# Row sums of an adjacency as TensorE products with a column of ones, quarter by quarter, and column sums shared by ScalarE and VectorE

## The chip, the cores and the metric

The kernel runs on the eight cores of one Trainium2 chip. Each core gets the whole input, does most of the work for itself, and writes two of the sixteen batches. The metric is the device time of the slowest core in microseconds (us).

## What is computed

The input is `x` (16 batches, 512 nodes, 128 features) and `adj` (512 x 512). Two graph layers follow each other, each with a residual and a layer norm behind it. The change concerns the degree of the nodes in the first layer:

```python
A_norm = A + jnp.eye(n)
deg = jnp.sum(A_norm, axis=0) + jnp.sum(A_norm, axis=1) - jnp.diagonal(A_norm)
dinv = jax.lax.rsqrt(deg)
A_hat = A_norm * dinv[:, None] * dinv[None, :]
agg = jnp.einsum('nm,bmd->bnd', A_hat, features)      # 16 batches
h = relu(batchnorm(agg.reshape(-1, d) @ W1.T + b1))   # statistics over all batches
out = batchnorm(h @ W2.T + b2)
...
# second layer: 8 Euler steps with the adjacency scaled by sigmoid(alpha), a small
# matrix w_eff and x0; only the two batches that the core owns are needed there
```

No batch can be aggregated before `deg` is there, and the first batch norm needs all sixteen batches.

## The kernel before

Everything is written by hand: each engine has its own program, and semaphores join them. `T = 4` quarters of the transposed adjacency, `A_T[:, t]` (128 partitions x 512), arrive by four transfers of 256 KB, with `adj_t_in[t]` for each. Every fp32 operand of a large product is split into a high part (type fp32r) and a low remainder (`_hi`, `_lo`), and a product is made of three TensorE passes: high by high, high by low, low by high.

The start of the program, ahead of the sixteen batches, is where the change lies:

- TensorE runs `wake_clock(5)`: five products of zeros, 512 columns wide, whose only use is to keep it busy. Then `r_power(0)` (one fp32 product for the small matrix of the second layer), `spread` (eight narrow products that lay the vector `c_n` out as a row in bank 3), four transposes of `A_sum` into bank 4, `r_power(1)`, again `wake_clock(5)`, six of eight `spread` products for `dinv`, `aggregate(0)` with twelve products of 512 columns, the last two `spread` products, and then batch after batch: `aggregate(b)`, `hidden(b - 1)`. `r_power(2)` stands behind `aggregate(1)`, `r_power(3)` behind `hidden(1)`.
- VectorE adds the four quarters up as they arrive (`A_sum`, line 651), evicts the powers of the small matrix (`r_powers(k)`, lines 644 and 645), takes `cs_dg` (line 660), reduces the transposed `A_sum` in bank 4 to the row sums `rs` (line 661), adds both to `deg` (line 662), takes the reciprocal of the root (line 663), and then makes `X_lo` of batch 1 (`x_low(1)`, line 667) and the four `Ah_lo[t]` (line 674).
- ScalarE makes all four column sums with the accumulating output of a copy (line 447), `X_hi` for batches 0 and 1 (`x_high`, line 442), `c_row`, the root (line 452), and the four `Ah_hi[t]` (line 456).
- GpSimd (POOL) makes the low parts of the powers (`r_low`, line 326), adds the identity to the diagonal blocks of `A_T` (line 339), which overwrites what the sums must have read, and splits `X_lo` of batch 0 between the second and the third of them (line 333).

An aggregated batch is scaled by VectorE (`ag`, line 698, which needs the row `dinv_row`), split by ScalarE (`ag_hi`) and VectorE (`ag_lo`, line 702), and enters `hidden`.

Of the kernel before, what the change touches and what calls it, by code (L numbers as in the profile page):

```python
# [17 lines left out]
F32 = mybir.dt.float32  # L18
# [6 lines left out]
P = 128  # L25
# [17 lines left out]
def gnn_core(nc, x, adj_t, adj, vectors, weights, out):  # L43
    B = x.shape[0]
    D = P
# [10 lines left out]
    with ExitStack() as ctx:  # L56
# [124 lines left out]
        def sem(name):  # L181
# [13 lines left out]

        A_sum_ready, A_tr, colsum_ready, eye_added, deg_ready, sd_ready, dinv_ready = (sem(n) for n in (
            "A_sum_ready", "A_tr", "colsum_ready", "eye_added", "deg_ready", "sd_ready", "dinv_ready"))
        Ah_hi_ready, Ah_ready, dinv_row_mm, dinv_row_ready = (sem(n) for n in (
# [34 lines left out]

        block = ctx.enter_context(nc.Block())

        def x_tile(b):
# [78 lines left out]
        def _(pool):  # L315
# [14 lines left out]
            for t in range(T):  # L330
                if t == 2:

                    pool.tensor_tensor(X_lo[:, 0], x_tile(0), X_hi[:, 0].bitcast(F32), ALU.subtract).wait_op(
                        X_hi_ready, 1, GE).then_inc(X0_split, 1)

                diag = A_T[:, t, t * P:(t + 1) * P]
                pool.wait_ge(colsum_ready, t + 1)
                pool.wait_ge(A_sum_ready, T - 1)
                pool.tensor_tensor(diag, diag, ident[:], ALU.add).then_inc(eye_added, 1)
            r_low(1)  # L340
            r_low(2)
# [91 lines left out]
        def _(act):  # L433
# [10 lines left out]

            for t in range(T):
                act.wait_ge(adj_t_in[t], 16)
                act.activation(sum_junk[:, t], A_T[:, t], ACT.Copy, accum_out=cs[:, t:t + 1]).then_inc(colsum_ready, 1)
            x_high(0)

            act.activation(c_row[:], bank[3], ACT.Copy).wait_op(c_row_mm, 1, GE).then_inc(c_row_ready, 1)  # L450
            x_high(1)
            act.activation(sd, deg, ACT.Sqrt).wait_op(deg_ready, 1, GE).then_inc(sd_ready, 1)

            act.wait_ge(dinv_ready, 1)
            for t in range(T):
                act.activation(Ah_hi[:, t], A_T[:, t], ACT.Copy, scale=dinv[:, t:t + 1]).wait_op(
                    eye_added, t + 1, GE).then_inc(Ah_hi_ready, 1)

            def agg_high(b):
# [158 lines left out]
        def _(dve):  # L618
# [28 lines left out]

            dve.wait_ge(adj_t_in[0], 16)
            for t in range(1, T):
                dve.wait_ge(adj_t_in[t], 16)  # L650
                added = dve.tensor_tensor(A_sum[:], A_T[:, 0] if t == 1 else A_sum[:], A_T[:, t],  # L651
                                          ALU.add).then_inc(A_sum_ready, 1)
                if t > 1:
                    added.wait_op(A_sum_ready, t - 1, GE)
                if t == 1:
                    dve.tensor_copy(R_pow[:, 0], ident[:])
            r_powers(0)

            dve.wait_ge(dve_link, constants_link)
            linked(dve.tensor_tensor(cs_dg, cs, dg1, ALU.subtract).wait_op(colsum_ready, T, GE))  # L660
            n = linked(dve.reduce_sum(rs, bank[4].rearrange("p (u q) -> p u q", u=T), AX.X).wait_op(A_tr, 1, GE))
            dve.tensor_tensor(deg, cs_dg, rs, ALU.add).wait_op(dve_link, n, GE).then_inc(deg_ready, 1)
            dve.reciprocal(dinv, sd).wait_op(sd_ready, 1, GE).then_inc(dinv_ready, 1)
            n = linked(dve.tensor_copy(dinv_hi, dinv).wait_op(dinv_ready, 1, GE))

            def x_low(b):
# [4 lines left out]
                dve_link, n, GE).then_inc(dinv_ready, 1)  # L671
            x_low(1)
# [4 lines left out]
            r_powers(1)  # L677
            dve.tensor_tensor(W1_lo[:], w1_raw, W1_hi[:].bitcast(F32), ALU.subtract).wait_op(
# [45 lines left out]
            for b in range(B - 1):  # L724
                agg_scale(b)
                if b >= 2:
                    z_stats(b - 2, 1)
                agg_low(b)
                if b >= 1:
                    z_stats(b - 1, 0)  # L730
                if b + 2 < B:
                    x_low(b + 2)
                if b == 0:
                    r_powers(2)
                    split_fb()
                if b == 2:
                    r_powers(3)
# [199 lines left out]
        def _(pe):  # L937
# [34 lines left out]
            def wake_clock(products):  # L972

                for _ in range(products):
                    pe.matmul(bank[0], ones[:], wake[:], start=True, stop=True)

            def aggregate(b):

                if b >= 2:

                    pe.wait_ge(ag32_ready, b - 1)
                if b == 0:
                    pe.wait_ge(X0_split, 1)
                for t in range(T):
                    k = slice(t * D, (t + 1) * D)
                    hi, lo = ((Ah_hi_ready, t + 1), (Ah_ready, t + 1)) if b == 0 else (
                        (X_split, b) if t == 0 else None, None)
                    last = split_mm(bank[b % 2], X_hi[:, b % 2, k], X_lo[:, b % 2, k], Ah_hi[:, t], Ah_lo[:, t],
                                    t == 0, t == T - 1, hi=hi, lo=lo, late="m")
                last.then_inc(agg_done, 1)  # L990

# [28 lines left out]
            def p_square(u, tiles=range(T)):  # L1020
# [12 lines left out]

            pe.wait_ge(A_sum_ready, T - 1)
            for u in range(T):
                last = pe.transpose(bank[4][:, u * P:(u + 1) * P], A_sum[:, u * P:(u + 1) * P], ident[:])
            last.then_inc(A_tr, 1)
            r_power(1)
            wake_clock(5)
            pe.wait_ge(dinv_ready, 2)  # L1040
            spread(bank[5], dinv_hi, dinv_lo, range(T - 1))
            aggregate(0)
            spread(bank[5], dinv_hi, dinv_lo, range(T - 1, T)).then_inc(dinv_row_mm, 1)
            for b in range(1, B):
                aggregate(b)
                if b == 1:
                    r_power(2)
                    pe.wait_ge(W_ready, FH)
# [5 lines left out]
                hidden(b - 1)  # L1054
                if b == 2:
                    r_power(3)
                if F_FROM <= b < F_FROM + 6:
# [208 lines left out]
```

## Time and profile before

| what | value |
|---|---|
| times of three runs | 187.5, 187.62, 185.86 us; median 187.5 |
| span of the profiled execution, slowest core (3) | 184.3 us |
| spans of the eight cores | 182.9 to 184.3 us |
| TensorE products, share of the span | 163.9 us, 89% |
| VectorE, ScalarE, GpSimd | 140.2, 95.8, 85.8 us |

The span runs from a core's first instruction to its last. The times of the runs hold what lies around it as well; the profiled execution's own time is not listed beside its span, so the span is set against the runs: the median lies 3.2 us above it, the fastest run 1.6 us. The first sixth of the span (to about 28 us) is the part that the change touches; behind it TensorE works through the batches.

### The profile page before, as it was taken

The numbers are of one execution on the slowest core, as the hardware profiler recorded it, in microseconds if no ns is written. First come the engines' busy times: TensorE is split into PE (matmuls) and PEld (weight loads), VectorE is DVE, ScalarE is ACT, GpSimd is POOL, SyncE is SP. The second block draws the span as 40 slices with busy tenths as digits, with TensorE's granted clock in tenths as the row PEclk, the third lists the DMA queues.
The fourth block names the chain that finished last, engine by engine and source line by source line (L and its number), as shares of the span: only waits on it lengthen the run. The fifth ranks groups of instructions, "written<-read, shape, count | busy, mean of one in ns | idle before, by whom it ended". The sixth has DMA issues, their size and how long they took to land.

```text
span 184.3 us, 2527 instructions; the slowest of 8 cores (182.9 to 184.3 us)
## 1 busy us (share of the span) xinstructions
PE 163.9 (89%) x831; PEld 134.0 (73%) x831; DVE 140.2 (76%) x278; ACT 95.8 (52%) x188; POOL 85.8 (47%) x120
## 2 busy tenths in 40 slices
PE   4659999999999999999079999899898999999990
PEld 3446868888888888886066766466667999999980
DVE  0189889998899979988977999997897822424674
ACT  2577335457755675550719999901666311111323
POOL 3042170200999999998970566337689100000001
PEclk9999999999999999999759999999999999999997
DMA  5798012212125000000000000000000000000003
GB/s 87 153 378 254 12 62 59 57 57 57 57 62 164 7 0 0 0 4 0 0 0 2 0 0 0 2 4 0 0 0 0 4 0 0 4 0 0 0 4 114
DMA packets 3900, 7.38 MB, mean 40 GB/s; under 512 B 432, under 2 KB 1072, under 8 KB 3760
## 3 DMA queue, kind: packets, MB, share of 16 engines
q1 hardware_dynamic: 3888, 7.22, 13.8%
q8 instruction: 7, 0.11, 0.3%
q14 instruction: 5, 0.04, 0.1%
HBM read 6.69 MB, written 0.52 MB: 39 GB/s over the span
## 4 chain that ended last, share of the span: by engine, by line
PE 56%; DVE 29%; ACT 6%; DMA 4%; issue 3%; SPq 0%; DVEq 0%; ACTq 0%
PE banks L945 50%; DMA A_T<-adj_t 4%; ACT zT L528 3%; DVE h_lo L790 3%; DVE st L768 3%; DVE h_hi L787 3%; PE banks L1089 2%; DVE x L840 1%; DVE small L760 1%; DVE Ah_lo L674 1%; DVE A_sum L651 1%; DVE ag_lo L702 1%; PE banks L1001 1%; DVE st_y L922 1%; ACT x_hi L572 1%
## 5 line engine op out<-in xcount | busy, mean ns | idle before, releaser
L945 PE MATMUL banks<-Ah_hi,X_hi 128*128 128x512 f32 x64 | 25.2, 393 | 0.0
L945 PE MATMUL banks<-Ah_lo,X_hi 128*128 128x512 f32 x64 | 25.0, 391 | 0.0
L945 PE MATMUL banks<-Ah_hi,X_lo 128*128 128x512 f32 x64 | 24.9, 389 | 0.0
L463 ACT ACTIVATE ag_hi<-ag 128x512 fp32r<-128x512 f32 x15 | 9.5, 635 | 25.6 <-DVE ag L698 25.6
L528 ACT ACTIVATE zT<-zT,small 128x1024 f32<-128x1024 f32 (+1 forms) x20 | 19.9, 1057 | 4.8 <-DVE small L762 4.8
L706 DVE BATCH_NORM_STATS2 st<-zT 128x6 f32<-128x512 f32 x28 | 19.0, 681 | 0.0
L594 ACT ACTIVATE V_hi<-V 128x256 fp32r<-128x256 f32 x16 | 6.4, 418 | 22.6 <-DVE V L891 22.6
L945 PE MATMUL banks<-V_hi,P_hi 128*128 128x256 f32 x64 | 18.1, 283 | 0.0
L945 PE MATMUL banks<-V_hi,P_lo 128*128 128x256 f32 x64 | 18.1, 283 | 0.0
L945 PE MATMUL banks<-V_lo,P_hi 128*128 128x256 f32 x64 | 18.1, 283 | 0.0
L429 POOL TENSOR_SCALAR y_out<-y_out,mv_y,rs_y 128x128 f32<-128x128 f32 x1 | 0.8, 787 | 37.2 <-DVE rs_y L924 37.2
L702 DVE TENSOR_TENSOR ag_lo<-ag,ag_hi 128x512 fp32r<-128x512 f32 x15 | 14.3, 953 | 4.1 <-ACT ag_hi L463 3.0
L470 ACT ACTIVATE zT<-banks 128x512 f32<-128x512 f32 x32 | 17.2, 591 | 0.0
L395 POOL TENSOR_TENSOR h_lo<-zT,h_hi 128x512 fp32r<-128x512 f32 x6 | 9.8, 1630 | 12.3 <-ACT h_hi L532 10.7
L891 DVE TENSOR_TENSOR V<-banks,ZB 128x256 f32<-128x256 f32 x12 | 4.9, 425 | 13.8 <-PE banks L945 13.8
L373 POOL TENSOR_TENSOR G<-G,g_tmp 128x384 f32<-128x384 f32 (+3 forms) x15 | 14.3, 975 | 0.7
L326 POOL TENSOR_TENSOR R_lo<-R_pow,R_hi 128x128 fp32r<-128x128 f32 (+2 forms) x4 | 3.4, 850 | 23.4 <-DVE R_hi L645 23.4
L945 PEld LDWEIGHTS banks<-Ah_lo,X_hi 128*128 128x128 f32 x64 | 12.0, 188 | 3.1 <-DVE Ah_lo L674 0.2
L363 POOL TENSOR_SCALAR g_tmp<-R_pow 128x128 f32<-128x128 f32 x36 | 13.5, 388 | 1.6
L945 PEld LDWEIGHTS banks<-Ah_hi,X_lo 128*128 128x128 f32 x64 | 12.0, 188 | 2.2
L945 PEld LDWEIGHTS banks<-Ah_hi,X_hi 128*128 128x128 f32 x64 | 12.0, 188 | 2.1
L945 PE MATMUL banks<-h_hi,W_hi 128*128 128x512 f32 x22 | 12.7, 575 | 0.0
(203 smaller groups left out, 484.2 us busy)
## 6 DMA issues: line engine op xcount, KB each, us to landing
X_ring<-x SPq DMA_DIRECT2D x14, 256.0 KB, 3.1
A_T<-adj_t SPq DMA_DIRECT2D x4, 256.0 KB, 7.2
A_n<-adj SPq DMA_DIRECT2D x1, 1024.0 KB, 10.5
X_own<-x SPq DMA_DIRECT2D x2, 256.0 KB, 3.9
out<-y_out SPq DMA_DIRECT2D x4, 128.0 KB, 1.8
raw<-weights SPq DMA_DIRECT2D x1, 320.0 KB, 8.7
vec<-vectors SPq DMA_DIRECT2D x1, 73.5 KB, 4.0
```

Source lines behind the costliest of these rows:

```text
L363: scaled = pool.tensor_scalar(g_tmp[:, g_slot(k)], R_pow[:, m], coef, 1.0, ALU.mult, ALU.mult)
L373: added = pool.tensor_tensor(G_32[:, slots], G_32[:, slots], g_tmp[:, slots], ALU.add).wait_op(pool_link, link, GE)
L395: pool.tensor_tensor(h_lo[j % SLOTS][:, 2], zT[:, 1, 2 * j + 1], h_hi[j % SLOTS][:, 2].bitcast(F32), ALU.subtract).wait_op(h_hi1, n + 1, G ...
L463: act.activation(ag_hi[:, b % 2], ag_32[:, b % 2], ACT.Copy).wait_op(ag32_ready, b + 1, GE).then_inc(ag_hi_ready, 1)
L470: act.activation(zT[:, f, b], z_bank(b, f), ACT.Copy).wait_op(z_done, FH * b + f + 1, GE).then_inc(z_stored, 1)
L528: act.activation(z, z, ACT.Relu, bias=t1[:, f:f + 1], scale=s1[:, f:f + 1]).then_inc(h_ready, 1)
L594: act.activation(V_hi[:, i % 2, t], V_32[:, t], ACT.Copy).wait_op(V_sum, T * i + t + 1, GE).then_inc(V_hi_ready, 1)
L702: dve.tensor_tensor(ag_lo[:, b % 2], ag_32[:, b % 2], ag_hi[:, b % 2].bitcast(F32), ALU.subtract).wait_op(ag_hi_ready, b + 1, GE).then_inc ...
L706: return dve.bn_stats(st1[:, f, b], zT[:, f, b]).wait_op(z_stored, FH * b + f + 1, GE)
L768: dve.bn_stats(st2[:, 2 * j + e], o_bank(j, e)).wait_op(o_done, 2 * j + e + 1, GE).then_inc(o_read, 1)
L787: dve.tensor_copy(hi, z).wait_op(h_ready, relu_count(j, 0, 2), GE).then_inc(h_hi0, 1)
L945: done = pe.matmul(dst, w, m, start=begin, stop=end, skip_group_check=shared)
```

## The change

The sum of the quarters, `A_sum`, and its four transposes are gone. Instead TensorE multiplies each quarter with one column of ones: `row_sums(t)` has four products, each with a block `A_T[:, t, u]` as the stationary operand and one column as the moving one, which add up over `t` in the first four columns of bank 4. Both operands are plain fp32. Column sums of quarters 0 and 2 stay on ScalarE, those of 1 and 3 go to a reduction on VectorE. The rest is order: the powers of the small matrix are moved forward by one step each, `X_hi` and `X_lo` of batch 1 are moved behind the splits of the adjacency, `wake_clock(5)` becomes `wake_clock(2)` and `wake_clock(4)`, and `aggregate(0)` takes its passes in another order, with the `spread` products of `dinv` between its tiles.

```diff
+            def row_sums(t):
+                pe.wait_ge(adj_t_in[t], 16)
+                for u in range(T):
+                    last = pe.matmul(bank[4][:, u:u + 1], A_T[:, t, u * P:(u + 1) * P], ones[:, 0:1].bitcast(F32),
+                                     start=t == 0 and u == 0,
+                                     stop=t == T - 1, skip_group_check=True)
+                last.then_inc(rowsum_mm, 1)
...
-            pe.wait_ge(A_sum_ready, T - 1)
-            for u in range(T):
-                last = pe.transpose(bank[4][:, u * P:(u + 1) * P], A_sum[:, u * P:(u + 1) * P], ident[:])
-            last.then_inc(A_tr, 1)
+            row_sums(0)
             r_power(1)
-            wake_clock(5)
-            pe.wait_ge(dinv_ready, 2)
-            spread(bank[5], dinv_hi, dinv_lo, range(T - 1))
-            aggregate(0)
-            spread(bank[5], dinv_hi, dinv_lo, range(T - 1, T)).then_inc(dinv_row_mm, 1)
+            row_sums(1)
+            wake_clock(2)
+            row_sums(2)
+            row_sums(3)
+            r_power(2)
+            wake_clock(4)
+            pe.wait_ge(X_hi_ready, 1)
+            for t in range(T):
+                aggregate_tile(0, t)
+                if t == 0:
+                    pe.wait_ge(dinv_ready, 2)
+                last = spread(bank[5], dinv_hi, dinv_lo, range(t, t + 1))
+            last.then_inc(dinv_row_mm, 1)
...
+            def column_sums(t):
                 dve.wait_ge(adj_t_in[t], 16)
+                dve.reduce_sum(cs[:, t:t + 1], A_T[:, t], AX.X).then_inc(colsum_dve, 1)
...
-            n = linked(dve.reduce_sum(rs, bank[4].rearrange("p (u q) -> p u q", u=T), AX.X).wait_op(A_tr, 1, GE))
-            dve.tensor_tensor(deg, cs_dg, rs, ALU.add).wait_op(dve_link, n, GE).then_inc(deg_ready, 1)
+            dve.tensor_tensor(deg, cs_dg, bank[4][:, 0:T], ALU.add).wait_op(rowsum_mm, T, GE).then_inc(deg_ready, 1)
+            n_rs = linked(dve.tensor_copy(rs, bank[4][:, 0:T]))
```

On GpSimd, `X_lo` of batch 0 moves from in front of the third diagonal block to in front of the fourth, and `r_low(1)` takes its old place; each block now waits for its own column sum and row sums.

TensorE's program between the `spread` of `c_n` and the first aggregation, before (names left of a comma are moving operands, `R_hi` rows are a power, `node` rows a `spread`):

```order
L1036 MATMUL banks<-ident,A_sum 128x128 x4
L945 MATMUL banks<-R_hi 128x128
L945 MATMUL banks<-R_lo,R_hi 128x128
L945 MATMUL banks<-R_hi,R_lo 128x128
L975 MATMUL banks<-wake,ones 128x512 x5
L968 MATMUL banks<-R_hi,node_hi 128x128
L969 MATMUL banks<-R_hi,node_lo 128x128
```

The same place in the changed kernel:

```order
L1049 MATMUL banks<-ones,A_T 128x1 x4
L950 MATMUL banks<-R_hi 128x128
L950 MATMUL banks<-R_lo,R_hi 128x128
L950 MATMUL banks<-R_hi,R_lo 128x128
L1049 MATMUL banks<-ones,A_T 128x1 x4
L980 MATMUL banks<-wake,ones 128x512 x2
L1049 MATMUL banks<-ones,A_T 128x1 x8
L950 MATMUL banks<-R_hi 128x256
L950 MATMUL banks<-R_lo,R_hi 128x256
L950 MATMUL banks<-R_hi,R_lo 128x256
L980 MATMUL banks<-wake,ones 128x512 x4
L987 MATMUL banks<-Ah_hi,X_hi 128x512
```

Four transposes became sixteen one-column products, a second power and six in place of five wide products of zeros stand ahead of the first aggregation, and the `spread` of `dinv` went behind it.

VectorE's program from the last column sum to the first scaled batch, before (`small` holds the short vectors):

```order
L660 TENSOR_TENSOR small<-small 128x4
L661 TENSOR_REDUCE small<-banks 128x4
L662 TENSOR_TENSOR small<-small 128x4
L663 RECIPROCAL small<-small 128x4
L664 CAST node_hi<-small 128x4
L670 TENSOR_TENSOR node_lo<-small,node_hi 128x4
L667 TENSOR_TENSOR X_lo<-X_ring,X_hi 128x512
L674 SCALAR_TENSOR_TENSOR Ah_lo<-A_T,small,Ah_hi 128x512 x4
L644 TENSOR_SCALAR R_pow<-banks 128x128
L645 TENSOR_SCALAR R_hi<-banks 128x128
```

The same place in the changed kernel:

```order
L656 TENSOR_REDUCE small<-A_T 128x1
L666 TENSOR_TENSOR small<-small 128x4
L668 TENSOR_TENSOR small<-small,banks 128x4
L669 COPY small<-banks 128x4
L670 RECIPROCAL small<-small 128x4
L671 CAST node_hi<-small 128x4
L677 TENSOR_TENSOR node_lo<-small,node_hi 128x4
L680 SCALAR_TENSOR_TENSOR Ah_lo<-A_T,small,Ah_hi 128x512 x4
L674 TENSOR_TENSOR X_lo<-X_ring,X_hi 128x512
L649 TENSOR_SCALAR R_pow<-banks 128x256
L650 TENSOR_SCALAR R_hi<-banks 128x256
```

The reduction of bank 4 left the chain to `deg`, the addition now reads bank 4 itself, and the split of batch 1 and a wider power stand behind the `Ah_lo` rows.

## Rows read from the trace of the kernel before

**Rows 1.** The page's line of TensorE's granted clock, 40 equal slices, in tenths
```profile
PEclk9999999999999999999759999999999999999997
```
**Rows 2.** Spans of the cores, with mean granted clock
```profile
core 0: 182.9 us, clock 0.976
...
core 3: 184.3 us, clock 0.975
```
**Rows 3.** Chain of waits, core 3: start us, us, what
```profile
27.79 32.34 PE banks L945 x144
```
**Rows 4.** Timeline of core 3 (start us, us, engine, line): TensorE's first narrow products
```profile
6.13 0.50 PEld L954 LDWEIGHTS banks<-vec,wTd 128*128 128x128 f32 x2 [1.81 <-DVE wTd L632]
...
6.72 0.33 PEld L969 LDWEIGHTS banks<-R_hi,node_lo 128*128 128x128 f32 x1
...
8.00 0.33 PEld L969 LDWEIGHTS banks<-R_hi,node_lo 128*128 128x128 f32 x1
8.11 0.41 PE L969 MATMUL banks<-R_hi,node_lo 128*128 128x128 f32 x1
```
**Rows 5.** Timeline of core 3, two successive weight loads late in the span
```profile
135.15 0.19 PEld L1125 LDWEIGHTS banks<-PT_hi,x_hi 128*128 128x128 f32 x1
135.26 0.19 PEld L1127 LDWEIGHTS banks<-PT_lo,x_hi 128*128 128x128 f32 x1
```
**Rows 6.** Weight loads of the four transposes: ns min/median/max, first and last start
```profile
L1036 PEld LDWEIGHTS banks<-ident,A_sum x4: 182/227/230, 11.4 to 11.9; 128*128 128x128 f32 x4
```
**Rows 7.** Timeline of core 3, TensorE around the first aggregation
```profile
13.02 2.20 PE L975 MATMUL banks<-wake,ones 128*128 128x512 f32 x5
...
16.23 0.44 PE L945 MATMUL banks<-Ah_hi,X_hi 128*128 128x512 f32 x1
...
18.90 0.40 PE L945 MATMUL banks<-Ah_lo,X_hi 128*128 128x512 f32 x1
...
19.30 0.45 PE L945 MATMUL banks<-Ah_hi,X_hi 128*128 128x512 f32 x1
```
**Rows 8.** Timeline of core 3, the chain to the degree and the splits
```profile
11.64 0.15 DVE L660 TENSOR_TENSOR small<-small 128x4 f32<-128x4 f32 x1
...
13.06 1.26 POOL L333 TENSOR_TENSOR X_lo<-X_ring,X_hi 128x512 fp32r<-128x512 f32 x1
13.32 1.03 DVE L662 TENSOR_TENSOR small<-small 128x4 f32<-128x4 f32 x1
...
14.89 2.57 ACT L456 ACTIVATE Ah_hi<-A_T,small 128x512 fp32r<-128x512 f32 x4 [0.30 <-DVE small L663]
...
15.31 0.68 DVE L667 TENSOR_TENSOR X_lo<-X_ring,X_hi 128x512 fp32r<-128x512 f32 x1
...
15.91 2.73 DVE L674 SCALAR_TENSOR_TENSOR Ah_lo<-A_T,small,Ah_hi 128x512 fp32r<-128x512 f32 x4
```
**Rows 9.** Timeline of core 3, VectorE beside a long GpSimd row
```profile
45.74 5.95 POOL L351 TENSOR_TENSOR Pn_lo<-Pn,Pn_hi 128x512 fp32r<-128x512 f32 x4 [10.76 <-ACT Pn_hi L485]
...
50.47 0.68 DVE L698 TENSOR_TENSOR ag<-banks,dinv_row 128x512 f32<-128x512 f32 x1
```
**Rows 10.** Timeline of core 3, TensorE from the second to the fourth batch
```profile
22.08 0.28 PE L945 MATMUL banks<-R_hi 128*128 128x256 f32 x1
...
27.79 0.50 PE L945 MATMUL banks<-ag_lo,W_hi 128*128 128x512 f32 x1 [0.36 <-DVE ag_lo L702]
...
29.52 0.39 PE L945 MATMUL banks<-Ah_hi,X_hi 128*128 128x512 f32 x1
```
**Rows 11.** Timeline of core 0, TensorE: last `spread` product, start of the second aggregation
```profile
8.90 0.41 PE L969 MATMUL banks<-R_hi,node_lo 128*128 128x128 f32 x1
...
17.63 0.45 PE L945 MATMUL banks<-Ah_hi,X_hi 128*128 128x512 f32 x1
```
**Rows 12.** Timeline of core 6, TensorE: wide products of zeros and a narrow one behind
```profile
11.21 2.44 PE L975 MATMUL banks<-wake,ones 128*128 128x512 f32 x5
...
14.80 0.28 PE L969 MATMUL banks<-R_hi,node_lo 128*128 128x128 f32 x1
```

More of the change, by code:

```diff
@@ L331, in _ @@
                 if t == 2:
+                    r_low(1)
+                if t == T - 1:
                     pool.tensor_tensor(X_lo[:, 0], x_tile(0), X_hi[:, 0].bitcast(F32), ALU.subtract).wait_op(
@@ L336, in _ @@
                 diag = A_T[:, t, t * P:(t + 1) * P]
-                pool.wait_ge(colsum_ready, t + 1)
-                pool.wait_ge(A_sum_ready, T - 1)
+                pool.wait_ge(*colsum(t))
+                pool.wait_ge(rowsum_mm, t + 1)
                 pool.tensor_tensor(diag, diag, ident[:], ALU.add).then_inc(eye_added, 1)
-            r_low(1)
             r_low(2)
@@ L442, in x_high @@
                 act.activation(X_hi[:, b % 2], x_tile(b), ACT.Copy).then_inc(X_hi_ready, 1)
-            for t in range(T):
+            for t in range(0, T, 2):
                 act.wait_ge(adj_t_in[t], 16)
-                act.activation(sum_junk[:, t], A_T[:, t], ACT.Copy, accum_out=cs[:, t:t + 1]).then_inc(colsum_ready, 1)
+                act.activation(sum_junk[:, t], A_T[:, t], ACT.Copy, accum_out=cs[:, t:t + 1]).then_inc(colsum_act, 1)
+                if t == 0:
+                    act.activation(c_row[:], bank[3], ACT.Copy).wait_op(c_row_mm, 1, GE).then_inc(c_row_ready, 1)
             x_high(0)
-            act.activation(c_row[:], bank[3], ACT.Copy).wait_op(c_row_mm, 1, GE).then_inc(c_row_ready, 1)
-            x_high(1)
             act.activation(sd, deg, ACT.Sqrt).wait_op(deg_ready, 1, GE).then_inc(sd_ready, 1)
@@ L457, in _ @@
                     eye_added, t + 1, GE).then_inc(Ah_hi_ready, 1)
+            x_high(1)
             def agg_high(b):
@@ L975, in wake_clock, with aggregate_tile @@
                     pe.matmul(bank[0], ones[:], wake[:], start=True, stop=True)
+            def aggregate_tile(b, t):
+                k = slice(t * D, (t + 1) * D)
+                if b == 0:
+                    pe.matmul(bank[0], X_hi[:, 0, k], Ah_hi[:, t], start=t == 0, stop=False).wait_op(
+                        Ah_hi_ready, t + 1, GE)
+                    pe.matmul(bank[0], X_hi[:, 0, k], Ah_lo[:, t], start=False, stop=False).wait_op(
+                        Ah_ready, t + 1, GE)
+                    last = pe.matmul(bank[0], X_lo[:, 0, k], Ah_hi[:, t], start=False, stop=t == T - 1)
+                    if t == 0:
+                        last.wait_op(X0_split, 1, GE)
+                else:
+                    last = split_mm(bank[b % 2], X_hi[:, b % 2, k], X_lo[:, b % 2, k], Ah_hi[:, t], Ah_lo[:, t],
+                                    t == 0, t == T - 1, hi=None if t else (X_hi_ready, b + 1),
+                                    lo=None if t else (X_split, b))
+                if t == T - 1:
+                    last.then_inc(agg_done, 1)
             def aggregate(b):
@@ L981, in aggregate @@
                     pe.wait_ge(ag32_ready, b - 1)
-                if b == 0:
-                    pe.wait_ge(X0_split, 1)
                 for t in range(T):
[L985 to L990, printed above, removed]
+                    aggregate_tile(b, t)
             def hidden(b):
@@ L1046, in _ @@
                 if b == 1:
-                    r_power(2)
+                    r_power(3)
                     pe.wait_ge(W_ready, FH)
```

36 lines of the change are left out of this document (16 added, 20 removed).

## The prediction

> **What bounds the kernel now.** I read the spans of the cores first, then the chain of waits, then the timeline of the start on each engine, and last the same stretch on other cores.
>
> The slowest core is 3, with 184.3 us; the fastest, core 0, has 182.9 [rows 2]. In the chain of waits the reader is to see where it settles on TensorE: from 27.79 us one piece of 144 products takes 32.34 us [rows 3], which is 0.225 us a product, some of them narrower than 512 columns. From there on TensorE paces the batches, and what comes behind them follows. So a change at the start is worth what it moves the start of the fourth batch's aggregation, 29.52 us on core 3 [rows 10], and no more.
>
> Ahead of that the start is a chain across engines. On core 3 the column sums are in hand at 11.64, the degree is done at 13.32 + 1.03 = 14.35, ScalarE begins `Ah_hi` at 14.89, the last `Ah_lo` ends at 15.91 + 2.73 = 18.64 [rows 8]. TensorE begins `aggregate(0)` at 16.23 and `aggregate(1)` at 19.30 [rows 7].
>
> The second thing to see is TensorE's pace. In its first stretch, weight loads of 128 columns follow each other by (8.00 - 6.72) / 6 = 0.213 us [rows 4]; late in the span two follow by 0.11 [rows 5]. The page's line of the granted clock reads nine tenths or more in both places [rows 1], so the level is read from the pace: 1.2 GHz at the start, 2.4 GHz later. The rise comes behind the wide products of zeros: five of them take 2.20 us on core 3, so it fell into them [rows 7], while core 6 needs 2.44 for its five and runs a narrow product fast only at 14.80, 3.6 us after the first wide one began [rows 12]. The narrow products before did not bring it.
>
> **What is removed.** Three additions of quarters, four transposes and the reduction of bank 4 leave the chain. The addition for `deg` took 1.03 us where one as small took 0.15, and it stood beside GpSimd's split from 13.06 to 14.32 [rows 8]. The new addition reads bank 4. Another addition with an operand in a bank took its usual 0.68 in the middle of GpSimd's work at 50.47 [rows 9], so I take 0.15 and keep 1.03 as the bound. The Trainium skill (SBUF — State Buffer, section "SBUF: two separate sides") says that GpSimd and a VectorE instruction with two SBUF inputs lock each other out for a whole instruction; by that rule the new addition, with one SBUF input, is free. The rows agree; with 1.03 the sum below would be about 0.4 us longer.
>
> **What is added on TensorE.** This is the step that decides. `row_sums(t)` has four fp32 products with a new stationary block each. The one fp32 product at the start shows as two weight loads [rows 4], so a quarter has eight. With one moving column a product takes next to nothing, and the pace is that of the loads. An fp32r load with a long queue behind it follows the last by 0.213 at the low level [rows 4], although its product starts only 0.11 later (8.00 to 8.11); late in the span the next load also waits 0.11 [rows 5]. So I take the load itself as 0.213: 8 x 0.213 = 1.71 us for a quarter, 6.8 for four.
>
> The lower bound is half of it. The transposes' loads show 0.227 us where those of the `spread` show 0.33 [rows 6, 4], 0.1 less, so a load that goes through in one pass may exist. The Trainium skill (TensorE: Matmul & The Clock Gate, section "LDWEIGHTS (loading the stationary operand)") puts a load at its columns over 1.2 GHz, which for 128 columns is an estimate of 107 ns. At the low level the rows show twice that, and they decide; with the page's figure the four quarters would take 3.4 us, which is the second rival.
>
> **The sum, core 3.** The next load after 8.00 can start at 8.21. From there, at the low level:
> - `row_sums(0)` 1.71, `r_power(1)` 3 x 0.213 = 0.64, `row_sums(1)` 1.71: 12.27.
> - `wake_clock(2)`: 2.20 / 5 = 0.44 each, 0.88: 13.15.
> - `row_sums(2)` and `(3)`, 3.42: 16.57.
>
> The last product starts 0.11 after its load and shows 0.41 [rows 4], so the sums are read at about 16.9, and `deg` is done at 17.05: 2.7 later than before, although three steps left the chain. `Ah_hi` begins at 14.89 + 2.7 = 17.59. Four take 2.57 and overlap, the first is done at 18.3. `Ah_lo` no longer has `X_lo` of batch 1 ahead of it and runs from 18.3 to 21.03.
>
> TensorE meanwhile runs `r_power(2)`, 0.64, and `wake_clock(4)`, 1.76, to 18.97, and begins `aggregate(0)` there. The rise comes 2 to 3.6 us after wide products begin at 16.57; I take 2.8, 19.4. One aggregation product at the low level fits before, 0.43. Eleven are left, 2.48, and four pairs of `spread` products at 0.17 each (19.30 - 18.90 - 0.225 [rows 7]), 0.68. So `aggregate(1)` begins at 22.6, 3.3 later than before.
>
> Part of it comes back. From `aggregate(1)` to the fourth aggregation before are 10.22 us; the products in it without `r_power(2)` are 12 + 6 + 12 + 6 + 3 = 39, 8.78 us. `r_power(2)`, 0.34 (three of 256 columns from 22.08 [rows 10]), is now paid ahead, and 1.1 us were waits, the last for `ag_lo` at 27.79 [rows 10]. VectorE gains 22.6 - 21.03 against 19.30 - 18.64, 0.9 us, on TensorE. That about pays for the `X_lo` of 0.68 [rows 8] and the wider powers that moved behind `Ah_lo`, so I take the waits as gone and keep 0 as the bound. The fourth aggregation begins at 22.6 + 8.8 = 31.4: 1.9 later, 186.2 us.
>
> **The other cores.** Before, the last quarter to arrive set the start. In the sum, TensorE's own queue does, and that starts with the `spread`, whose last product begins at 8.90 on core 0 and 8.11 on core 3 [rows 11, 4]. Core 0 thus comes 0.8 later to `aggregate(1)`: 23.4, against its own 17.63 [rows 11]. That is 5.8 later, less 1.44 regained: 182.9 + 4.3 = 187.2, the slowest core. Against 184.3 this is +2.9 us, and on the median of the runs 187.5 + 2.9 = **190.4 us**.
>
> Moved steps that I cost at nothing: the column sums (ScalarE and VectorE have them ready before 13 us, TensorE's sums come at 16.9); `r_low(1)` and the split on GpSimd (done by about 17 while TensorE is at `r_power(2)` and the zeros; were GpSimd later, `aggregate(0)` would wait for `X0_split` at its third pass); and `x_high(1)` behind `Ah_hi` (0.6 of ScalarE, needed at 22.6).
>
> **The rivals.**
> 1. The clock rises during the row sums, since TensorE no longer pauses. For it: there is no gap from 6.13 on. Against it: narrow products on core 6 did not bring it. At the earliest, 3.6 us after 6.13, the first quarter runs slow and the rest at half the price: 9.92 + 0.32 + 3 x 0.86 + 0.44 = 13.26. `deg` is done at 13.7, 0.65 earlier; `Ah_hi` is there at 14.95, and `aggregate(1)` begins at 14.95 + 12 x 0.225 + 0.68 = 18.3. That is 1.0 early on core 3, but 1.5 late on core 0 (19.1). With 0.34 regained there, core 0 ends at about 184.1, so the time is 187.3; a later rise goes up from there, to 189.
> 2. One-pass loads at 0.107: the queue is done at 13.17, the zeros at 15.57, the rise at 16.0, and `aggregate(1)` begins at 16.0 + 2.48 + 0.68 = 19.1 on core 3 and 19.9 on core 0, which ends at 182.9 + 2.3 - 0.34 = 184.9: 188.1.
> 3. The other side: both of these at once, so that TensorE is never late. Then the degree follows the last column sum: from 11.64, done at about 12.0, 2.35 earlier, and `aggregate(1)` begins at 16.7, 2.65 earlier. The power and the `X_lo` behind `Ah_lo` take back about 0.6 before the fourth aggregation: 185.5, faster. It decides from a quarter's row sums under about 0.6 us.
>
> **How the numbers follow.** The forecast has 0.58, the rivals 0.20, 0.13 and 0.09 in this order. The forecast's own range takes the rise at 2 or 3.6, the waits regained or not, and core 3 or core 0 as the slowest: 188.9 to 191.9. Rivals 1 and 2 lie between 187 and 189. For 8 in 10 the range goes from 186.3 to 191.9. It leaves out rival 3 and some tails. About 1% (1.9 us) is what a measurement of this kernel can tell from no change. Faster by over that: 0.11 (rival 3 and a little of the others). Within: 0.40 (rivals 1 and 2, the low end of the forecast). Slower: 0.49.
>
> **What would show it.** In the profile after: eight weight loads a quarter, 0.21 us apart; the addition for `deg` at about 17 and 0.15 long; five to six us of row sums and powers without a gap on TensorE; `aggregate(1)` at 22 to 23.5 us; no wait at the third pass of `hidden(1)`. Loads 0.11 apart or less in the row sums would make the forecast wrong, and so would an `Ah_hi` that begins before 15 us.

## The result

The changed kernel takes 190.66 us (median of four runs, 190.43 to 190.84), the kernel before 187.11 in the four runs beside it (185.86 to 187.62): a ratio of 1.0153, with a 95% interval of 1.0117 to 1.0189. It is slower, by about as much as forecast (190.4). That the forecast comes within 0.3 us is luck: the queue of row sums in it holds, but three other terms are off by 1 to 2 us each and nearly cancel. The experiments below take them apart. Some executions of a program on eight cores run at a lower clock on a die; they are left out of all numbers here.

The page after has the slowest core at 189.1 us, its run at 190.6. The spans of the cores, as in [rows 2]:

```profile
core 3: 187.5 us, clock 0.981
...
core 6: 189.1 us, clock 0.984
```

The chain of waits of core 6 (start us, us, what), which answers to [rows 3] and runs through the start:

```profile
8.60 1.60 PE banks L1049 x8
...
13.61 3.21 PE banks L1049 x16
...
29.67 1.24 DVE b_hi L696
31.43 0.61 DVE ag L705
32.06 0.64 ACT ag_hi L468
32.74 58.45 PE banks L950 x258
```

The reader is to see two things. From 6.2 to 28 us the chain never leaves TensorE: the products with ones (line 1049) are on it with 6.4 us (1.60 twice and 3.21), where the chain before went through VectorE and the arrival of a quarter. The degree itself isn't on it: `aggregate(0)` begins when TensorE is through with its own queue. And from 28 to 32.7 the chain lies on VectorE and ScalarE; only then does the long TensorE piece begin.

TensorE's timeline on core 6 answers to [rows 4, 7, 10] (start us, us, engine, line, and the idle time before in brackets):

```profile
8.29 1.83 PEld L1049 LDWEIGHTS banks<-ones,A_T 128*128 128x128 f32 x8
8.39 1.81 PE L1049 MATMUL banks<-ones,A_T 128*128 128x1 f32 x8
...
9.99 0.33 PEld L950 LDWEIGHTS banks<-R_hi 128*128 128x128 f32 x1
10.06 0.45 PE L950 MATMUL banks<-R_hi 128*128 128x128 f32 x1
...
13.41 3.41 PE L1049 MATMUL banks<-ones,A_T 128*128 128x1 f32 x16
16.68 0.56 PE L950 MATMUL banks<-R_hi 128*128 128x256 f32 x1
...
19.17 0.63 PE L987 MATMUL banks<-Ah_hi,X_hi 128*128 128x512 f32 x1
...
22.86 0.40 PE L989 MATMUL banks<-Ah_lo,X_hi 128*128 128x512 f32 x1
...
24.40 0.45 PE L950 MATMUL banks<-Ah_hi,X_hi 128*128 128x512 f32 x1
...
32.74 0.50 PE L950 MATMUL banks<-ag_hi,W_hi 128*128 128x512 f32 x1 [0.62 <-ACT ag_hi L468]
...
34.52 0.40 PE L950 MATMUL banks<-Ah_hi,X_hi 128*128 128x512 f32 x1
```

Four products show as eight weight loads (PEld) and eight product records (PE). The load behind them begins 9.99 - 8.29 = 1.70 us later, which is 0.213 us a load; from product to product a quarter takes 10.06 - 8.39 = 1.67 us. At 16.68 TensorE goes on to `r_power(2)`. `aggregate(0)` begins at 19.17, its products are fast (0.40 in place of 0.63) only from about 22.5, `aggregate(1)` begins at 24.40 and the fourth aggregation at 34.52, where it was 29.52 on the slowest core before [rows 10].

The other engines of core 6, in the same columns, as in [rows 8]:

```profile
15.67 1.27 POOL L338 TENSOR_TENSOR X_lo<-X_ring,X_hi 128x512 fp32r<-128x512 f32 x1
...
16.85 0.16 DVE L668 TENSOR_TENSOR small<-small,banks 128x4 f32<-128x4 f32 x1 [4.52 <-PE banks L1049]
...
17.55 2.56 ACT L460 ACTIVATE Ah_hi<-A_T,small 128x512 fp32r<-128x512 f32 x4 [0.30 <-DVE small L670]
...
18.31 2.74 DVE L680 SCALAR_TENSOR_TENSOR Ah_lo<-A_T,small,Ah_hi 128x512 fp32r<-128x512 f32 x4 [0.45 <-ACT Ah_hi L460]
...
29.52 1.29 POOL L329 TENSOR_TENSOR R_lo<-R_pow,R_hi 128x512 fp32r<-128x512 f32 x1 [3.24 <-DVE R_hi L650]
29.67 1.23 DVE L696 CAST b_hi<-b 128x128 fp32r<-128x128 f32 x1
...
31.34 0.68 DVE L705 TENSOR_TENSOR ag<-banks,dinv_row 128x512 f32<-128x512 f32 x1
```

VectorE had been waiting with the column sums for 4.52 us when TensorE's sums came: the column sums, which the change also moved, cost nothing.

### The profile page after: what moved, and what is told of

The parts are those of the page before. It is cut to its first block, busy times and chain, and to the rows that moved or that the text cites. A ratio compares the mean times of both kernels' runs of the same rounds, so it can differ in the third digit from the quotient of the medians.

```text
span 189.1 us, 2581 instructions; the slowest of 8 cores (187.5 to 189.1 us)
## 1 busy us (share of the span) xinstructions
PE 171.7 (91%) x860; PEld 142.1 (75%) x860; DVE 137.6 (73%) x277; ACT 94.7 (50%) x184; POOL 85.9 (45%) x120
## 4 chain that ended last, share of the span: by engine, by line
PE 65%; DVE 23%; ACT 6%; issue 2%; DMA 2%; SPq 0%; DVEq 0%; ACTq 0%
PE banks L950 52%; ACT zT L533 3%; PE banks L1049 3%; DVE h_lo L795 3%; DVE h_hi L792 3%; DVE st L773 3%; DMA vec<-vectors 2%; PE banks L1118 1%; PE banks L980 1%; DVE small L765 1%; DVE x L845 1%; PE banks L1018 1%; DVE st_y L927 1%; ACT x_hi L577 1%; DVE x_lo L852 1%
## 5 line engine op out<-in xcount | busy, mean ns | idle before, releaser
L950 PE MATMUL banks<-Ah_hi,X_hi 128*128 128x512 f32 x60 | 23.6, 393 | 0.0
L950 PE MATMUL banks<-Ah_hi,X_lo 128*128 128x512 f32 x60 | 23.5, 392 | 0.0
L950 PE MATMUL banks<-Ah_lo,X_hi 128*128 128x512 f32 x60 | 23.3, 389 | 0.0
L599 ACT ACTIVATE V_hi<-V 128x256 fp32r<-128x256 f32 x16 | 6.4, 419 | 22.6 <-DVE V L896 22.6
L709 DVE TENSOR_TENSOR ag_lo<-ag,ag_hi 128x512 fp32r<-128x512 f32 x15 | 13.2, 883 | 3.5 <-ACT ag_hi L468 2.4
L355 POOL TENSOR_TENSOR Pn_lo<-Pn,Pn_hi 128x512 fp32r<-128x512 f32 x4 | 6.0, 1527 | 19.7 <-ACT Pn_hi L490 19.7
L367 POOL TENSOR_SCALAR g_tmp<-R_pow 128x128 f32<-128x128 f32 x36 | 14.0, 402 | 1.6
L705 DVE TENSOR_TENSOR ag<-banks,dinv_row 128x512 f32<-128x512 f32 x16 | 11.0, 688 | 4.7 <-PE banks L950 3.0
L950 PEld LDWEIGHTS banks<-Ah_hi,X_lo 128*128 128x128 f32 x60 | 11.3, 188 | 2.7 <-DVE X_lo L674 0.3
L950 PEld LDWEIGHTS banks<-Ah_lo,X_hi 128*128 128x128 f32 x60 | 11.3, 188 | 2.1
L950 PEld LDWEIGHTS banks<-Ah_hi,X_hi 128*128 128x128 f32 x60 | 11.3, 188 | 2.1
```

The costliest lines, as they stand in the source:

```text
L355: pool.tensor_tensor(Pn_lo[:, t], Pn_32[:, t], Pn_hi[:, t].bitcast(F32), ALU.subtract).wait_op(Pn_hi_ready, t + 1, GE).then_inc(Pn_ready, 1)
L367: scaled = pool.tensor_scalar(g_tmp[:, g_slot(k)], R_pow[:, m], coef, 1.0, ALU.mult, ALU.mult)
L599: act.activation(V_hi[:, i % 2, t], V_32[:, t], ACT.Copy).wait_op(V_sum, T * i + t + 1, GE).then_inc(V_hi_ready, 1)
L705: dve.tensor_tensor(ag_32[:, b % 2], bank[b % 2], dinv_row[:], ALU.mult).wait_op(agg_done, b + 1, GE).then_inc(ag32_ready, 1)
L709: dve.tensor_tensor(ag_lo[:, b % 2], ag_32[:, b % 2], ag_hi[:, b % 2].bitcast(F32), ALU.subtract).wait_op(ag_hi_ready, b + 1, GE).then_inc ...
L950: done = pe.matmul(dst, w, m, start=begin, stop=end, skip_group_check=shared)
```

## The experiments

Each kernel is set against the kernel before in runs beside it, so the ratios compare between calls. The median of the kernel before lies between 187.1 and 188.2 from call to call, and was lowest beside the change. On this scale the change has 1.0153; against 188.0 to 188.2, as in the calls below, it would have 1.013 to 1.014.

**The row sums at a fraction of their price.** e1 leaves the whole change and loads the adjacency as bf16.

```diff
-  pe.matmul(bank[4][:, u:u + 1], A_T[:, t, u * P:(u + 1) * P], ones[:, 0:1].bitcast(F32), ...)
+  pe.matmul(bank[4][:, u:u + 1], A_T[:, t, u * P:(u + 1) * P].bitcast(BF16)[:, 1::2],
+            ones[:, 0:1].bitcast(BF16)[:, 1:2], ...)
```

> The row sums multiply only the upper 16 bits of each word of the adjacency (as bf16), so the sums are rounded; one record per product in place of two, all else is the change. Theory (the price of the change is the weight loads of the row sums, 0.21 us each at the low clock, one after the other): a load takes about half, 0.107 us, so a quarter costs 0.86 in place of 1.71 us, the addition for deg moves from 16.85 to about 13.5 us on core 6, and the whole kernel with it: about 187.3 us (186.5 to 188.3). Rival 1 (the price lies in the moved powers, splits and column sums): deg earlier, the time within 0.5 us of 190.7. Rival 2 (the clock still rises at the same time, about 22.4 us, whatever the row sums take): about 189.5 us.

Measured: 184.6 us, ratio 0.9838 (0.9786 to 0.9890), 3.1% of 188, 5.9 us, less than the change, and more than the theory asked (187.3 us). The row sums are rounded here. TensorE and VectorE on core 6, their timeline:

```profile
8.46 0.23 PEld L1050 LDWEIGHTS banks<-ones,A_T 128*128 128x128 bf16 x4
8.47 0.31 PE L1050 MATMUL banks<-ones,A_T 128*128 128x1 bf16 x4
8.64 0.45 PE L951 MATMUL banks<-R_hi 128*128 128x128 f32 x1
...
10.50 0.41 PE L1050 MATMUL banks<-ones,A_T 128*128 128x1 bf16 x8
10.77 0.56 PE L951 MATMUL banks<-R_hi 128*128 128x256 f32 x1
...
11.01 0.16 DVE L669 TENSOR_TENSOR small<-small,banks 128x4 f32<-128x4 f32 x1
```

A quarter takes 8.64 - 8.47 = 0.17 us in place of 1.67, a tenth and not a half: half as many records, each 0.04 in place of 0.21. All row sums together are 0.17 + 0.17 + 0.27 = 0.6 us against 1.67 + 1.67 + 3.27 = 6.6, and the addition for `deg` begins at 11.01 in place of 16.85. The 5.8 us reach the time in full, so the products with ones in fp32, each with its weight loads, are the price of this change. That it is the load and not the product behind it is argued, not shown: the two follow each other at one pace, and e1 has bf16 in both operands. The Trainium skill (TensorE: Matmul & The Clock Gate, section "Weight-path perf modes — Fast Weight Load (FWL) and DoubleRow") says that a full load of 128 columns is read in four chunks at once, but only where the type isn't fp32. The records here agree: 0.21 against 0.04, a factor of five, more than the about two that the section gives as measured. Whether that mode was on, no row shows.

**The rest of the change alone.** e2 keeps every move and goes back to the old sums.

```diff
-  row_sums(0) ... row_sums(3), column_sums(1), column_sums(3)
+  A_sum on VectorE, four transposes, reduce_sum(rs, bank[4]); four column sums on ScalarE
   (kept: powers moved ahead, x_high(1) and x_low(1) behind the splits, wake_clock(4),
    aggregate_tile and spread in turns)
```

> Everything that the change moves, but the row sums as before: VectorE adds the quarters, TensorE transposes the sum, VectorE reduces; all four column sums on ScalarE. Theory (the row sums on TensorE are the whole price): no slower than the kernel before, 186 to 187.5 us. Rival (the moved powers and the splitting of f and b on VectorE before the second scaling cost by themselves): 188.5 us or more, with aggregate(1) as early as before and a longer way from aggregate(1) to aggregate(3) than before's 10.2 us.

Measured: 187.9 us, ratio 1.0013 (0.9978 to 1.0049), no difference, as the theory has it. But the moved work isn't free: from `aggregate(1)` to the fourth aggregation it takes 10.1 to 10.4 us, no more than before, but no less either, although `r_power(2)` has left that stretch.

**The wait that was to vanish.** The chain after shows what stands ahead of the second scaling: `r_powers(3)`, then the splitting of f and b, whose cast takes 1.23 us beside GpSimd's `R_lo`. e5 moves the splitting.

```diff
                 if b == 0:
                     r_powers(3)
+                if b == 2:
                     split_fb()
```

> The change with VectorE's splitting of f and b (b, b_hi, b_lo, f_lo) moved from b == 0 to b == 2 of its loop, one edit. Theory (the wait ahead of hidden(1) is left because r_powers(3) and this splitting now both stand ahead of the second scaling, beside GpSimd's R_lo): the second scaling begins at about 29.4 in place of 31.34 us on core 6, hidden(1) does not wait, aggregate(3) comes 0.8 to 0.9 us earlier: about 189.9 us (189.5 to 190.2). Rival (the wait moves to the next batch, since VectorE has the same work in the same stretch): within 0.3 us of 190.7.

Measured: 189.58 us, ratio 1.0108 (1.0044 to 1.0171), 0.8 us less than the change by the ratios and 1.1 by the medians, though the intervals overlap. The timeline is clearer. Core 6, VectorE and TensorE:

```profile
28.39 0.68 DVE L705 TENSOR_TENSOR ag<-banks,dinv_row 128x512 f32<-128x512 f32 x1
...
30.99 0.39 PE L951 MATMUL banks<-ag_hi,W_hi 128*128 128x512 f32 x1
...
35.66 0.23 DVE L696 CAST b_hi<-b 128x128 fp32r<-128x128 f32 x1
```

The scaling now follows `r_powers(3)`, `hidden(1)` has no wait ahead of it, and from `aggregate(1)` to the fourth aggregation it is 8.90 to 8.93 us on every core, in place of 10.10 to 10.29. The cast alone takes 0.23.

**The clock.** In the change the high level came late, on the slowest core about 5.8 us after the row sums (16.68 to 22.5). e4 puts eight wide products ahead of them, to see if the row sums hinder the rise.

```diff
+            wake_clock(8)
             row_sums(0)
```

> The change with eight more wide warming products (3.41 us at the low clock) ahead of the first row sums. Theory A (the late rise of the clock comes from the load-bound one-column products ahead of the wide ones; a clock that is up is kept through them): the rise comes at 11 to 14 us, the later row sums have loads of 0.107 us, aggregate(0) begins at about 20 and runs at the high level, aggregate(1) at 23 to 24: 189 to 190.5 us, no slower than the change. Theory B (load-bound products let the clock fall or keep it from rising, whatever ran before): the eight products only add their 3.4 us: 193.5 to 194.5 us.

Measured: 191.33 us, ratio 1.0185 (1.0140 to 1.0231), between the two. Core 6, busy time of each engine in stretches of 4 us (PE, PEld, DVE, ACT, POOL; the last three columns are the granted clock, the share of the DMAs and GB/s):

```profile
12.00:16.00 4.00, 4.00 (x32) 3.81 (x30) 1.32 (x4) 0.00 (x0) 1.33 (x3) 0.95 0.67 220
16.00:20.00 4.00, 4.00 (x16) 3.71 (x16) 1.51 (x7) 1.73 (x4) 2.14 (x3) 0.50 0.25 62
```

and the row sums of the same core on TensorE's timeline:

```profile
12.36 0.95 PE L1049 MATMUL banks<-ones,A_T 128*128 128x1 f32 x8
...
14.95 2.79 PE L1049 MATMUL banks<-ones,A_T 128*128 128x1 f32 x16
```

Each theory holds on some cores. The high level does come before or within the first row sums, and the record of a quarter's row sums then takes 0.95 us in place of 1.81. But on core 6 it is lost again within the last sixteen products (2.79 us, where two times 0.95 would be 1.9), and the granted clock stands at 0.50, which is 1.2 GHz, from 16 to 20 us, with TensorE busy without a gap. On six cores it fell so, on two (4 and 5) it held.

e9 takes three of the four warming products ahead of `aggregate(0)` away.

```diff
             r_power(2)
-            wake_clock(4)
+            wake_clock(1)
```

> The change with one warming product ahead of aggregate(0) in place of four. Theory A (the clock rises when it rises; the products of aggregate(0) wake it as well as warming products do, and the three only delay): aggregate(0) begins at about 17.9 in place of 19.2 on core 6 and waits once for Ah_lo; aggregate(1) 0.6 us earlier: 190.1 us. Theory B (the warming products bring the rise forward; with a wait for Ah_lo behind one product it comes later): aggregate(1) 1 us or more later, 191.5 us or more.

Measured: 192.4 us, ratio 1.0214 (1.0166 to 1.0262): theory B. It is slower than the change by 0.6% of 188, 1.1 us; the intervals overlap, but `aggregate(1)` comes 1.2 us later on the latest core (table below). e11 goes the other way, on top of e5.

```diff
-            wake_clock(4)
+            wake_clock(7)
```

> e5 (the change with the splitting of f and b later) with seven warming products ahead of aggregate(0) in place of four. Theory (as in e10): the rise 3 to 4 us after r_power(2) on all cores, aggregate(0) at 20 us, aggregate(1) at 23.4 on the slowest cores in place of 24.5: 188.7 us (188.2 to 189.3). Rival: the rise as late as in e5 (3.3 to 6.3 us), three products more at 0.43 us each: 190.3 us or more.

Measured: 190.69 us, ratio 1.0129 (1.0081 to 1.0178), against 1.0108 with four: the theory missed, the rival is nearer. From the timelines of all cores (start of the first product of each aggregation; us):

| kernel | warming products | `aggregate(0)` starts, mean | from it to `aggregate(1)`: mean, longest | `aggregate(1)` on the latest core | from there to the fourth, mean |
|---|---|---|---|---|---|
| the kernel before | 5 | 15.65 | 3.02, 3.08 | 19.53 | 10.21 |
| the change | 4 | 19.04 | 4.66, 5.23 | 24.40 | 10.15 |
| e9 | 1 | 18.34 | 6.30, 6.97 | 25.58 | 10.10 |
| e5 | 4 | 18.99 | 4.55, 5.34 | 24.55 | 8.91 |
| e11 | 7 | 20.43 | 3.97, 4.63 | 26.02 | 8.91 |
| e2 | 4 | 14.97 | 5.56, 6.57 | 22.17 | 10.22 |
| e7 | 5 | 14.96 | 4.48, 4.93 | 20.20 | 8.92 |
| e12 | 5 | 15.05 | 4.20, 4.66 | 19.90 | 8.91 |
| e1 | 4 | 13.16 | 4.73, 6.31 | 19.16 | 10.31 |
| e8 | 4 | 13.51 | 5.12, 6.89 | 20.52 | 8.91 |
| e6 | 4 | 14.18 | 5.10, 6.31 | 20.37 | 8.92 |
| e10 | 6 | 15.43 | 4.26, 4.76 | 20.57 | 8.91 |

In the kernel before six of the eight `spread` products stand ahead of `aggregate(0)`, about 0.5 us, and its profiled execution was near its fastest. With that set off, `aggregate(0)` still takes about a microsecond more in the change, on the slowest core 1.6: the clock is up before it begins in the one, and not in the other. e2's lack of a difference is made of two halves too: `aggregate(0)` begins 0.7 us earlier and takes longer.

More warming products shorten `aggregate(0)`, but past four or five they delay its start by more than that. Between the cores of one program `aggregate(0)` differs by up to 2.7 us (4.16 to 6.89 in e8), and the time is that of the latest. What decides the moment of the rise on a core isn't settled by these runs.

**Towards a better kernel.** e7 is e2 with two edits.

```diff
-                    split_fb()            # at b == 0
+                    split_fb()            # at b == 2
-            wake_clock(4)
+            wake_clock(5)
```

> The kernel of e2 (all moves of the change, row sums as before) with two edits: the splitting of f and b moved to b == 2 as in e5, and five warming products ahead of aggregate(0) in place of four, as in the kernel before. Theory (e2's moves gain what e5 shows once VectorE's queue is mended, and the late rise of the clock on five of e2's cores, 6 to 8 us after the warming products, came with the four products and the gap behind them): aggregate(1) to aggregate(3) 9.0 us in place of 10, rise at 3.2 to 3.7 us on all cores as in the kernel before: 186.0 us (185.3 to 186.8). Rival (the rise is no matter of the count): rise still 6 to 8 us late on some cores, 187 to 187.5 us.

Measured: 186.21 us, ratio 0.9893 (0.9852 to 0.9933). The way to the fourth aggregation came as expected, 8.92 us. The rise did so in part: no core has more than 4.93 us in `aggregate(0)`, where e2 has 6.57, but on six cores its first products still run at the low pace, on none in the kernel before.

e3 and e12 test the prediction's claim that the addition for `deg` took long because of GpSimd beside it: e3 in the kernel before, e12 in e7.

```diff
 e3 (kernel before): X_lo of batch 0 first, the four diagonal additions behind deg
+            pool.wait_ge(deg_ready, 1)
             for t in range(T): ... pool.tensor_tensor(diag, diag, ident[:], ALU.add)
 e12 (e7): the four diagonal additions first, X_lo of batch 0 behind deg
+            pool.wait_ge(deg_ready, 1)
             pool.tensor_tensor(X_lo[:, 0], x_tile(0), ...)
```

> The kernel before with one edit: GpSimd splits X_lo of the first batch first and adds the identity to the diagonal blocks only when deg is done, so nothing of GpSimd stands beside VectorE's addition for deg. Theory (the addition took 1.03 us because GpSimd worked on SBUF beside it, as the prediction has it): 0.15 us, and the start of the first aggregation 0.7 to 0.9 us earlier, 187.2 us against 188.1 of the kernel before. Rival (the four diagonal additions, 0.46 us each, now stand between deg and Ah_hi and cost the same): no difference, 187.8 to 188.4 us.

> The kernel of e7 (row sums as before, the change's other moves, the later splitting, five warming products) with GpSimd's split X_lo of the first batch moved behind the four diagonal additions and behind deg. Theory (the addition for deg, 128x4, lasts as long as the GpSimd split that stands beside it: 1.0 to 1.1 us on seven cores of e7, 0.16 on the one where it began first): 0.15 us on all cores, Ah_hi 0.9 us earlier, X_lo still in hand before the third product of aggregate(0): 185.3 us against 186.2 of e7 (184.8 to 185.9). Rival (aggregate(0) now waits for X_lo, or the quarter's arrival sets the time anyway): 186 to 186.8 us.

Measured: e3 186.75 us, 0.9923 (0.9892 to 0.9954), 1.4 us less than the kernel before; e12 185.59 us, 0.9871 (0.9837 to 0.9905), where the theory had 185.3, with an interval that overlaps e7's. The addition beside the split on core 0 of e7:

```profile
12.45 1.28 POOL L339 TENSOR_TENSOR X_lo<-X_ring,X_hi 128x512 fp32r<-128x512 f32 x1
12.65 1.09 DVE L668 TENSOR_TENSOR small<-small 128x4 f32<-128x4 f32 x1
```

and on core 0 of e12, where the split waits for it:

```profile
13.55 0.28 DVE L666 TENSOR_TENSOR small<-small 128x4 f32<-128x4 f32 x1
...
13.96 1.28 POOL L342 TENSOR_TENSOR X_lo<-X_ring,X_hi 128x512 fp32r<-128x512 f32 x1 [0.16 <-DVE small L666]
```

In e7 the addition ends with the split (13.74 and 13.73). In e3 it doesn't go down to 0.15 everywhere: it takes 0.19 to 0.79, since there `X_lo` stands a little ahead of it, and where that isn't done yet, the addition ends with it. So the length of the addition is GpSimd's doing.

What that is worth is not shown. Counted from the end of the last `A_sum` addition (means of the eight cores, us):

| kernel | `Ah_hi` begins | `aggregate(0)` begins |
|---|---|---|
| the kernel before | 3.57 | 5.07 |
| e3 | 3.04 | 5.01 |
| e7 | 3.52 | 4.42 |
| e12 | 2.82 | 4.32 |

`Ah_hi` gains 0.5 to 0.7 us, the first aggregation 0.1: in e12 TensorE is still at its power and its zeros until then. So the traces don't say where the 1.4 us of e3 come from.

**The row sums kept, in two bf16 halves.** e6 has a second set of four products for the remainder, which VectorE makes.

```diff
+                dve.tensor_tensor(A_lo[:, t], A_T[:, t], A_T[:, t].bitcast(BF16)[:, 1::2], ALU.subtract)
...
+            row_sums_low(0) ... row_sums_low(3)    # A_lo as bf16 times ones
+            split_fb() at b == 2; column sums 0, 2, 3 on ScalarE, 1 on VectorE; r_low(1) one diagonal block earlier
```

> A version meant to keep the precision and drop the price. Each quarter is taken as two bf16 parts: the upper 16 bits of each word as they lie, and the rest, which VectorE subtracts into a bf16 tile; TensorE multiplies both with a column of ones, 8 loads a quarter in bf16 in place of 8 records in fp32. The column sums of three quarters go to ScalarE, VectorE takes the second quarter's alone, and the splitting of f and b moves to b == 2 as in e5. Theory (the price was the fp32 loads alone, and the wait at hidden(1) was VectorE's queue): the half of e1 keeps its gain but for VectorE's last subtraction and one more ScalarE pass (together 0.5 to 1.0 us), and e5's 1.1 us comes on top: 184.5 us (183.8 to 185.5), 2% under the kernel before. Rival (the wait only moves: VectorE and GpSimd on the same SBUF data, or X_hi behind the third column sum): 186 to 188 us.

Measured: 185.63 us, ratio 0.9857 (0.9817 to 0.9896), 1.4% under the kernel before, but 1.1 us over the forecast and just past its bound. e8 adds e5's edit to e1, e10 gives e6 six warming products.

```diff
 e8:  e1 with split_fb() at b == 2
 e10: e6 with wake_clock(6) in place of wake_clock(4)
```

> e1 and e5 together, to see whether their gains add up; the row sums are rounded as in e1. Theory (two separate costs): 184.9 less 1.1, 183.8 us (183.3 to 184.3). Rival (with the kernel 5.8 us earlier the second wait is covered by another): 184.7 to 185.2 us.

> e6 with six warming products ahead of aggregate(0) in place of four. Theory (more wide products without a pause bring the rise forward): the rise comes 2 to 4.5 us after r_power(2) on all cores, in place of 3.8 to 7.9; aggregate(0) begins 0.4 to 0.9 us later, but runs at the high level: the slowest core's aggregate(1) at 19.0 to 19.5 in place of 20.4 us, 184.8 us (184.2 to 185.4). Rival (the rise is no matter of the count): the two products only add 0.4 to 0.9 us: 186.0 to 186.5 us.

Measured: e8 186.1 us, 0.9885 (0.9832 to 0.9938); e10 186.23 us, 0.9889 (0.9843 to 0.9935). Both theories missed. In e8 the way to the fourth aggregation is shorter by 1.4 us, as the table shows, but its latest core comes 1.4 us later to `aggregate(1)` than e1's (20.52 against 19.16): 0.8 of it because its last quarter came late, so that `aggregate(0)` began at 13.63 and not at 12.85, and 0.6 within `aggregate(0)`. The intervals overlap, so nothing is gained or lost. e10 is e11's case again: no gain. Of the versions that keep the sums in full or in two halves, e6 and e12 are the fastest, 1.3 to 1.4% under the kernel before; with e7 and e10 they are equal within what was measured.

## Why the prediction was right, and where it was wrong

**Right, to a tenth or two.** Loads of 0.213 us, 1.71 a quarter: measured 0.213, and 1.67 to 1.70. From the last `spread` product to `r_power(2)` the sum has 16.57 + 0.11 - 8.11 = 8.57 us; it is 8.50 on core 6 (8.18 to 16.68) and 8.49 on cores 0 and 3. On core 6, whose `spread` ended nearly where the sum begins, the sums are read at 16.85 for the forecast's 16.9, `deg` is done at 17.01 (17.05), `Ah_hi` begins at 17.55 (17.59), `Ah_lo` at 18.31 (18.3), `aggregate(0)` at 19.17 (18.97). Rival 2, loads at half the price, is excluded by the 1.67, and rival 1, a clock that rises in the row sums, by the equal pace of all four quarters.

**Also right: what a late start is worth.** From the fourth aggregation to the end of the slowest core it is 154.8 us before (184.3 - 29.52), 154.6 after (189.1 - 34.52), 154.3 in e1 (183.6 - 29.26, core 7) and 154.4 in e9 (190.1 - 35.70). e7 and e12 have about a microsecond more (184.3 - 28.70 = 155.6 in e12).

**The addition for `deg`.** It took 0.16 with an operand in a bank, from 16.85 on, while GpSimd's split ran to 15.67 + 1.27 = 16.94, and e7 and e12 show that the long one before was GpSimd's doing. The rule that the prediction cites from the Trainium skill (SBUF — State Buffer, section "SBUF: two separate sides") agrees with these rows.

**Wrong: "so I take the waits as gone".** This step failed, by 1.4 us. On core 3 `aggregate(1)` to the fourth aggregation takes 33.08 - 22.83 = 10.25 us after, as long as before (10.22), where 8.8 was forecast. The prediction set VectorE's added work off against 0.9 us that it gains up to `aggregate(1)`, and didn't follow its queue from there to the second scaling. The gain is never used. VectorE's scalings and the cast for b on core 3, before:

```profile
20.20 0.69 DVE L698 TENSOR_TENSOR ag<-banks,dinv_row 128x512 f32<-128x512 f32 x1
...
23.78 0.67 DVE L689 CAST b_hi<-b 128x128 fp32r<-128x128 f32 x1
...
25.30 0.68 DVE L698 TENSOR_TENSOR ag<-banks,dinv_row 128x512 f32<-128x512 f32 x1
```

and after:

```profile
23.73 0.69 DVE L705 TENSOR_TENSOR ag<-banks,dinv_row 128x512 f32<-128x512 f32 x1 [0.65 <-ACT dinv_row L507]
...
28.23 1.23 DVE L696 CAST b_hi<-b 128x128 fp32r<-128x128 f32 x1
...
29.90 0.68 DVE L705 TENSOR_TENSOR ag<-banks,dinv_row 128x512 f32<-128x512 f32 x1
```

The first scaling begins 0.90 us after `aggregate(1)` in both (20.20 - 19.30 and 23.73 - 22.83): it waits for `dinv_row`, which ScalarE copies out once the last `spread` product is done, and VectorE's lead goes into that wait. From the first scaling to the second it is 5.10 us before and 6.17 after. `r_powers(3)`, 512 columns in place of 256, now stands between them, and the cast for b, beside GpSimd's `R_lo` in both, takes 1.23 us in place of 0.67. e5 gives back 1.2 us on every core between `aggregate(1)` and the fourth aggregation, and its 8.9 is the 8.8 of the forecast. "Keep 0 as the bound" did name the case.

**Wrong: "I take 2.8, 19.4" for the rise, and core 0 as the slowest.** `aggregate(1)` was given as 22.6 on core 3 and 23.4 on core 0 and began there at 22.83 and 23.35, which looks right. But in this execution `spread` ended half a microsecond earlier on both (7.57 and 8.38 for 8.11 and 8.90), so the way from there took 15.3 and 15.0 us in place of 14.5, for the later rise. On core 6 it took 16.2 (8.18 to 24.40): 5.8 us to the rise where the range, read from two cores before, ended at 3.6. That 22.83 and 23.35 came out as forecast is luck. So the slowest core came a microsecond behind core 0, and with the waits the span is 189.1, 1.9 us over the 187.2 of the sum.

**Wrong, and it hid the others: span and time.** The sum set its +2.9 us on the median, as if the profiled execution were a median one, 3.2 us between span and time. After, the run of 190.6 has a span of 189.1, and in e1 the run of 185.17 one of 183.6: the difference is 1.5 to 1.6 us. So the span of 184.3 belongs to an execution of about 185.9 us, near the fastest of the runs shown. Against it the change costs 4.8 us of span, not 2.9. The span grew by 1.9 us more than forecast, and the distance from span to time was taken 1.6 to 1.7 too wide: the two cancel, and 190.4 came out for 190.66.

The mechanism, fp32 products with their weight loads in TensorE's queue at the low level, is shown by e1 and e2 together. That the late rise is due to the row sums isn't: with sums of 0.6 us (e1) or none (e2) it comes as late on some cores, and in e3, with the order of the kernel before on TensorE, one core takes 5.03 us for `aggregate(0)`. The cause of the late rise stays open.

## What to carry to other kernels

Don't price a product by its columns alone: here a product with a single moving column and an fp32 stationary block showed two loads and cost 0.42 us at 1.2 GHz, and a tenth of that in bf16, with rounded sums. Before a step is moved ahead of another, list what then stands ahead of the next thing that TensorE waits for, and what runs on GpSimd at that moment; a lead counts only up to the next wait. And pair a profiled span with the run that it came from, not with the median.

## What the hardware showed that was not expected

- A VectorE cast with one SBUF input (`b_hi`, 128x128) also waits for GpSimd: 1.23 us after, from 29.67 to 30.90, ending with GpSimd's `R_lo` (29.52 + 1.29 = 30.81), against 0.23 in e5, where it stands elsewhere, and 0.67 on core 3 before, where it also ends with `R_lo` (23.78 + 0.67 = 24.45, 23.63 + 0.74 = 24.37). The Trainium skill (SBUF — State Buffer, section "Who interferes with whom") counts copies and casts in a two-port mode among what locks GpSimd out and is locked out; the row agrees.
- TensorE was busy without a gap from 6.20 us on core 6 after, and its products stayed at the pace of the low level until about 22.5. In e4 the high level was lost while TensorE was busy, with row sums alone (the granted clock went to 0.50).
- The page's line of the granted clock can't be read for the first stretch: it shows 9 tenths and more after too, while the pace is that of 1.2 GHz; only once the high level had been there did a fall show, in e4.
